# DLRM inference: one of every 26 gathered tiles fetched row by row from two other queues, and interaction products copied in two-bank chunks

## The edit

In every second block from block 3 on (15 blocks), tile 0 is not gathered by GpSimd. Its 128 row addresses, in bytes, are computed once at the start, turned by small DMAs into a row of `direct_at` for each of the 15 turns, loaded into registers, and each of the 128 rows is fetched by a DMA of 512 bytes: 72 by SP, in three batches of 24 registers, and 56 by ScalarE, in seven batches of 8 between its copies. The fetches run a pair or two ahead, into two halves of a buffer `direct`. Beside this a block's products are formed in two chunks of eight groups over two PSUM banks instead of five chunks, and VectorE alone copies them, 16 copies a chunk; only in the last block does ScalarE still copy its half. The top layers share one PSUM bank. `table_rows` moves within VectorE's program.

```diff
+ROW_BYTES = 4 * P
+SP_ROWS = 72
+SP_LOAD = 24
+ACT_LOAD = 8
+DIRECT = 0
...
-    groups_per_bank = BANK // (QUADS * FIELDS)
...
+    per_bank = BANK // (QUADS * FIELDS)
+    wide = 2 * per_bank
+    p_chunks = [(0, wide), (wide, 2 * wide)]
...
-        p_bank = [pb(f"p_bank{i}", [P, BANK]) for i in range(3)]
-        top1_bank = pb("top1_bank", [P, BANK])
+        p_wide = [pb(f"p_wide{i}", [P, 2 * BANK]) for i in range(2)]
+        top_bank = pb("top_bank", [P, BANK])
...
+            def direct_rows(turn, half, name, reuse):
+                if reuse:
+                    sp.wait_ge(s_trans, NT * (2 * turn - 1) + 1)
+                    sp.nop(nofuse=True)
+                for r0 in range(0, SP_ROWS, SP_LOAD):
+                    with ExitStack() as held:
+                        regs = [held.enter_context(sp.register(f"{name}{half}_{r0 + k}")) for k in range(SP_LOAD)]
+                        sp.load(regs, direct_at[:, bass.ds(turn, 1), r0:r0 + SP_LOAD].rearrange("a t p -> a (t p)"))
+                        for k in range(SP_LOAD):
+                            at = sp.snap(regs[k], donate=True, min_val=0, max_val=(FIELDS * VOCAB - 1) * ROW_BYTES)
+                            sp.dma_start(direct[r0 + k:r0 + k + 1, half, :].bitcast(U8),
+                                         table_bytes[bass.ds(at, ROW_BYTES)].rearrange("(a n) -> a n", a=1)
+                                         ).then_inc(s_direct_sp[half], 16)
...
+            with sp.Fori(1, PAIRS // 2 - 1) as u:
+                direct_rows(2 * u, 1, "sp_loop", True)
+                direct_rows(2 * u + 1, 0, "sp_loop", True)
...
-                gather_block(2 * i + 1, 1, True)
+                gather_block(2 * i + 1, 1, True, [k for k in range(GATHERS) if k != DIRECT])
...
+            def ahead(i, half, part, first):
...
+                    act.load(regs, direct_at[:, bass.ds(i, 1), r0:r0 + ACT_LOAD].rearrange("a t p -> a (t p)"))
+                    for k in range(ACT_LOAD):
...
+                        act.dma_start(direct[r0 + k:r0 + k + 1, half, :].bitcast(U8),
+                                      table_bytes[bass.ds(at, ROW_BYTES)].rearrange("(a n) -> a n", a=1)
+                                      ).then_inc(s_direct_act[half], 16)
...
-                if not first:
-                    products_kept(2 * i - 1, 1, 3)
-                    products_kept(2 * i - 1, 1, 4)
+                ahead(i, half, 0, first)
                 vectors(2 * i, 0, 1)
+                ahead(i, half, 1, first)
                 vectors(2 * i, 0, 2)
-                products_kept(2 * i, 0, 0)
-                products_kept(2 * i, 0, 1)
+                ahead(i, half, 2, first)
                 vectors(2 * i, 0, 3)
...
-                for to, at in pieces(par, m, range(QUADS // 2)):
+                for to, at in pieces(par, m, range(QUADS)):
                     last = nc.vector.tensor_copy(to, at)
...
+                    if half is not None and k == DIRECT:
+                        pe.wait_ge(s_direct_sp[half], 16 * SP_ROWS * fetched)
+                        pe.wait_ge(s_direct_act[half], 16 * ACT_ROWS * fetched)
+                        at = direct[:, half, :]
...
-                if m >= 3 or not first:
-                    pe.wait_ge(s_dots_v, same_bank_before(b, m))
-                    pe.wait_ge(s_dots_a, same_bank_before(b, m))
+                if not first:
+                    pe.wait_ge(s_dots_v, NP * (b - 1) + m + 1)
```

More of the change, by code:

```diff
@@ L8 @@
 U32 = mybir.dt.uint32
+U8 = mybir.dt.uint8
 ALU = mybir.AluOpType
@@ L39, in dlrm_kernel @@
     t_last = [(0, 4), (4, 8), (8, 10), (10, 12), (12, GATHERS)]
-    p_last = [0, 1, 2, 3, 4]
+    p_last = [(0, 4), (4, 8), (8, 12), (12, 14), (14, 16)]
     def segments(k0, k1):
@@ L53, in segments @@
         return got
-    groups_per_bank = BANK // (QUADS * FIELDS)
[L58 to L66, removed]
-    NP = len(p_chunks)
-    assert all(QUADS * FIELDS * g1 <= P * t_last[c][1] for c, (_, _, g1) in zip(p_last, p_chunks))
+    per_bank = BANK // (QUADS * FIELDS)
+    wide = 2 * per_bank
+    p_chunks = [(0, wide), (wide, 2 * wide)]
+    p_need = [-(-QUADS * FIELDS * g1 // P) for _, g1 in p_chunks]
+    p_need = [next(c for c, (_, k1) in enumerate(t_chunks) if k1 >= need) for need in p_need]
+    NP = len(p_chunks)
+    assert 2 * wide * QUADS == BLOCK and NT == 4 and p_need == [1, 3]
+    assert all(QUADS * FIELDS * g1 <= P * k1 and g1 - g0 <= per_bank for (_, k1), (g0, g1) in zip(t_last, p_last))
+    TURNS = PAIRS - 1
+    ACT_ROWS = P - SP_ROWS
+    assert SP_ROWS % SP_LOAD == 0 and ACT_ROWS == 7 * ACT_LOAD and PAIRS % 2 == 0
     with ExitStack() as ctx:
@@ L84, in dlrm_kernel @@
         tw1_pair = sb("tw1_pair", [P, RUN, TOP1])
-        index_sb = sb("index_sb", [P, (1 + BLOCKS) * GATHERS], I32)
+        index_sb = sb("index_sb", [P, (1 + BLOCKS) * GATHERS + 2 * TURNS], I32)
         xT_sb = first_sb[:, 0:SAMPLES]
@@ L104, in dlrm_kernel @@
         rows = sb("rows", [P, 2, GATHERS], U32)
+        direct_wrap = sb("direct_wrap", [P, TURNS])
+        direct_clip = sb("direct_clip", [P, TURNS])
+        direct_row = sb("direct_row", [P, TURNS])
+        direct_byte = sb("direct_byte", [P, TURNS], I32)
+        direct_at = sb("direct_at", [1, TURNS, P], I32)
+        direct = sb("direct", [P, 2, EMB])
         gathered = sb("gathered", [P, 2, GATHERS, EMB])
@@ L135, in dlrm_kernel @@
         s_rows = sem("s_rows")
+        s_direct_math = sem("s_direct_math")
+        s_direct_byte = sem("s_direct_byte")
+        s_direct_first = sem("s_direct_first")
+        s_direct_at = sem("s_direct_at")
+        s_direct_sp = [sem(f"s_direct_sp{h}") for h in range(2)]
+        s_direct_act = [sem(f"s_direct_act{h}") for h in range(2)]
         s_gather = [[sem(f"s_gather{p}_{k}") for k in range(GATHERS)] for p in range(2)]
@@ L153, in dlrm_kernel, with last_bank, last_pieces @@
         out_row = out.rearrange("(a s) o -> a (s o)", a=1)
-        HEAD = (1 + 2) * GATHERS
-        def same_bank_before(b, m):
-            return NP * b + m - 2 if m >= 3 else NP * (b - 1) + (m + 4 if m + 3 < NP else m + 1)
+        table_bytes = emb.rearrange("f v d -> (f v d)").bitcast(U8)
+        IDX = GATHERS + 2 * TURNS
+        HEAD = IDX + 2 * GATHERS
+        B_LAST = BLOCKS - 1
         def pieces(par, m, samples):
-            _, g0, g1 = p_chunks[m]
+            g0, g1 = p_chunks[m]
             s0, s1 = BLOCK * par + QUADS * g0, BLOCK * par + QUADS * (g1 - 1) + 1
-            view = p_bank[m % 3][:, 0:(g1 - g0) * QUADS * FIELDS].rearrange("p (q j g) -> p q j g", j=QUADS, g=FIELDS)
+            view = p_wide[m].rearrange("p (b x) -> p b x", b=2)[:, :, 0:per_bank * QUADS * FIELDS]
+            view = view.rearrange("p b (q j g) -> p b q j g", j=QUADS, g=FIELDS)
+            for j in samples:
+                for q, (lo, hi) in enumerate(runs):
+                    to = dots[QUAD * q:QUAD * q + FIELDS, 0:hi - lo, s0 + j:s1 + j:QUADS]
+                    yield (to.rearrange("p g (b q) -> p b q g", b=2), view[QUAD * j:QUAD * j + FIELDS, :, :, j, lo:hi])
+        def last_bank(m):
+            return p_wide[m // 2 % 2][:, BANK * (m % 2):BANK * (m % 2 + 1)]
+        def last_pieces(m, samples):
+            g0, g1 = p_last[m]
+            s0, s1 = BLOCK + QUADS * g0, BLOCK + QUADS * (g1 - 1) + 1
+            view = last_bank(m)[:, 0:(g1 - g0) * QUADS * FIELDS].rearrange("p (q j g) -> p q j g", j=QUADS, g=FIELDS)
             for j in samples:
@@ L178, in _ @@
             sp.dma_start(tw1_pair[:], pair_weights).then_inc(s_pair, 16)
+            sp.wait_ge(s_direct_byte, 1)
+            with nc.allow_non_contiguous_dma("one column of 128 addresses becomes one row"):
+                sp.dma_start(direct_at[:, 0, :], direct_byte[:, 0:1]).then_inc(s_direct_first, 16)
+                for t in range(1, TURNS):
+                    sp.dma_start(direct_at[:, t, :], direct_byte[:, t:t + 1]).then_inc(s_direct_at, 16)
+            def direct_rows(turn, half, name, reuse):
[11 more added lines that the diff above has]
+                                         ).then_inc(s_direct_sp[half], 16)
+            sp.wait_ge(s_direct_first, 16)
+            direct_rows(0, 1, "sp_first", False)
+            sp.wait_ge(s_direct_at, 16 * (TURNS - 1))
+            direct_rows(1, 0, "sp_second", False)
+            with sp.Fori(1, PAIRS // 2 - 1) as u:
+                direct_rows(2 * u, 1, "sp_loop", True)
+                direct_rows(2 * u + 1, 0, "sp_loop", True)
+            direct_rows(TURNS - 1, 1, "sp_last", True)
             most = SAMPLES - PAIR
@@ L192, in _, with gather_block @@
                                     pattern=[[-1, P]], channel_multiplier=1).then_inc(s_ident, 1)
-            def gather_block(b, par, reuse):
+            def gather_block(b, par, reuse, tiles=range(GATHERS)):
                 pool.wait_ge(s_rows, b + 1)
@@ L198, in gather_block @@
                     pool.nop(nofuse=True)
-                for k in range(GATHERS):
```

(186 more changed lines are left out.)

4 lines of the change are left out of this document (2 added, 2 removed).

## The program it belongs to

```python
h = relu(dense_x @ bw1 + bb1)
x_bottom = relu(h @ bw2 + bb2)                      # 2048 x 128
sparse_embs = emb_tables[field_idx, sparse_x]       # 2048 x 26 rows of 128 f32 (512 bytes each)
combined = concatenate([x_bottom[:, None, :], sparse_embs], axis=1)   # 2048 x 27 x 128
interactions = einsum('bfd,bgd->bfg', combined, combined)
x_int = interactions[:, rows, cols]                 # upper triangle, 351 products per sample
t = relu(concatenate([x_bottom, x_int], axis=-1) @ tw1 + tb1)
t = relu(t @ tw2 + tb2)
return sigmoid(t @ tw3 + tb3)
```

## Where the time went without the edit

| | before |
|---|---|
| median of 3 runs | 539.38 us (539.38 to 539.88) |
| profiled execution | 540.06 us, span 538.1 us |
| POOL (GpSimd) busy | 394.1 us (73%), 422 instructions |
| PE (TensorE matmul) busy | 395.5 us (73%) |
| ACT (ScalarE) busy | 324.8 us (60%) |
| DVE (VectorE) busy | 286.8 us (53%) |
| granted TensorE clock, mean | 0.673 of full speed |
| packets of the gathers' DMA queue | 13312, 27.29 MB, 19.1% of 16 engines' span |

### Profiler output for the unedited kernel

How to read it: one execution, slowest core, us unless ns; L and a number is a source line. 1 busy time by engine, 2 the same in 40 slices (tenths; PEclk the granted TensorE clock), 3 DMA queues, 4 the chain that set the end, 5 groups by cost and what they waited for, 6 DMA issues and landing times.

```text
span 538.1 us, 8632 instructions
## 1 busy us (share of the span) xinstructions
PE 395.5 (73%) x1888; PEld 314.8 (58%) x1888; DVE 286.8 (53%) x1459; ACT 324.8 (60%) x1621; POOL 394.1 (73%) x422
## 2 busy tenths in 40 slices
PE   2767668686777876778776787767867777696875
PEld 1656556574656665557654675546656665475755
DVE  2354755546474454655547464454754547555464
ACT  1464866647676565765647666465765647656484
POOL 6777777777777777777777777777777777777770
PEclk9975868566685756857577576765768556675656
DMA  3212121111211221222121212211112112111120
GB/s 111 53 52 54 54 56 51 53 54 54 52 51 54 54 53 50 54 54 53 49 54 54 53 49 54 54 54 49 53 54 54 50 52 54 54 51 51 54 55 1
DMA packets 13928, 28.44 MB, mean 53 GB/s; under 512 B 6863, under 2 KB 7120, under 8 KB 13905
## 3 DMA queue, kind: packets, MB, share of 16 engines
q0 software_dynamic: 13312, 27.29, 19.1%
q1 hardware_dynamic: 606, 1.04, 0.7%
HBM read 28.29 MB, written 0.01 MB: 53 GB/s over the span
## 4 chain that ended last, share of the span: by engine, by line
POOL 66%; issue 29%; PE 1%; ACT 1%; DMA 1%; POOLq 1%; DVE 0%
POOL gathered L200 66%; DMA gathered<-in_emb,rows 1%; ACT dots L224 1%; PE top_bank L417 1%; PE p_bank L403 0%; POOLq L206 0%; POOLq L70 0%; PE t_bank L384 0%; DVE dots L343 0%; DVE vecs L341 0%; POOLq L198 0%; POOLq L195 0%; PE top_bank L425 0%; PE top_bank L430 0%; DVE top L303 0%
## 5 line engine op out<-in xcount | busy, mean ns | idle before, releaser
L200 POOL DMA_INDIRECT gathered<-in_emb,rows x416 | 393.5, 946 | 128.6 <-issue 126.5
L316 DVE COPY dots<-p_bank 26x28 f32<-26x28 f32 (+3 forms) x1280 | 240.4, 188 | 139.5 <-PE p_bank L403 121.7
L224 ACT COPY dots<-p_bank 26x28 f32<-26x28 f32 (+3 forms) x1280 | 242.5, 189 | 62.8 <-PE p_bank L403 47.1
L384 PE MATMUL t_bank<-ident,gathered 128*128 128x128 f32 x416 | 150.2, 396 | 133.0 <-DMA gathered<-in_emb,rows 131.5
L403 PE MATMUL p_bank<-vecs 128*128 128x104 f32 x1024 | 193.4, 353 | 1.1 <-ACT vecs L216 1.1
L384 PEld LDWEIGHTS t_bank<-ident,gathered 128*128 128x128 f32 x416 | 74.1, 186 | 196.9 <-DMA gathered<-in_emb,rows 189.6
L403 PEld LDWEIGHTS p_bank<-vecs 128*128 128x128 f32 x1024 | 176.3, 261 | 10.3 <-issue 6.1
L216 ACT COPY vecs<-t_bank 128x494 f32<-128x494 f32 (+4 forms) x323 | 76.9, 303 | 142.2 <-PE t_bank L384 140.9
L417 PE MATMUL top_bank<-dots,tw_pair 128*128 128x128 f32 x224 | 49.5, 412 | 1.4 <-ACT dots L224 1.4
L417 PEld LDWEIGHTS top_bank<-dots,tw_pair 128*128 128x128 f32 x224 | 48.6, 326 | 1.7 <-DVE dots L316 1.7
L303 DVE TENSOR_SCALAR top<-top_bank,square_sb 128x128 f32<-128x128 f32 x16 | 5.6, 350 | 74.0 <-PE top_bank L417 74.0
(11 more groups left out here) (17 smaller groups left out, 31.8 us busy)
## 6 DMA issues: line engine op xcount, KB each, us to landing
gathered<-in_emb,rows POOLq DMA_INDIRECT x416, 2.5
tw_pair<-in_pair_weights SPq DMA_DIRECT2D x1, 448.0 KB, 4.4
square_sb<-in_square SPq DMA_DIRECT2D x1, 227.5 KB, 3.1
index_sb<-in_index SPq DMA_DIRECT2D x1, 195.0 KB, 3.1
first_sb<-in_first SPq DMA_DIRECT2D x1, 117.0 KB
index_sb<-in_index SPq DMA_DIRECT2D x1, 19.5 KB, 1.6
probabilities<-prob SPq DMA_DIRECT2D x1, 7.5 KB
probabilities<-prob SPq DMA_DIRECT2D x1, 0.5 KB
```

Of the source, the lines that this page charges most:

```text
L200: nc.gpsimd.indirect_dma_start(gathered[:, par, k, :], None, table, bass.IndirectOffsetOnAxis(rows[:, par, k:k + 1], 0)).then_inc(s_gather ...
L224: last = nc.scalar.copy(to, at)
L316: last = nc.vector.tensor_copy(to, at)
L384: last = nc.tensor.transpose(t_bank[c % 2][:, (k - k0) * P:(k - k0 + 1) * P], gathered[:, par, k, :], ident[:])
```

## Forecast, written ahead of the run

The prediction took GpSimd's gathers, 1.25 us apart, to bound the kernel: 539.4 us less 18.8 us for 15 gathers gives 520.6 us, plus about 1 us for a rougher tail, so 521.5 us, range 519 to 546.

## Timing with the edit

The edit cost 6.9% of the run time.

| | before | changed |
|---|---|---|
| median | 539.61 us (539.38 to 539.88, 4 runs) | 577.16 us (572.61 to 581.01, 4 runs) |
| profiled execution | 540.06 us, span 538.1 us | 572.61 us, span 570.7 us |
| gathers: busy + idle before them | 393.5 + 128.6 us | 378.5 + 176.0 us |
| granted TensorE clock, mean | 0.673 | 0.707 |

The ratio is 1.0692 (95% interval 1.0614 to 1.0771): the changed kernel is 37.5 us slower. Its profiled execution is the fastest of the four and lies 32.6 us above that of before. One of the 13 runs of the kernel before that stood beside the later experiments took 588.89 us, in a slower state of the chip; no median or ratio here uses it.

What follows compares the result with a forecast made beforehand.

Steps and rivals of the forecast that it cites:

- GpSimd bounds the kernel, 1.25 us a gather: GpSimd's chain: gathers and their issue, 66% and 29% of the span, keep 416 gathers 1.25 us apart without a gap.
- 15 gathers less take 18.8 us away: GpSimd's chain: 15 gathers taken out at 1.25 us each save 18.8 us; a pair then lasts 31.25 us.
- TensorE only follows: TensorE sets no pace; gathers only wait for a block two earlier, with some 16 us of slack.
- SP and ScalarE have time for their fetches: Row issues at 0.26 us: SP needs 19 us and ScalarE 15 us a pair of 31.25 us, so both fit.
- The strongest way to the other side: Register-address issue with its load costs clearly more than 0.26 us; at 0.48 us a row, some 553 us; slower given 0.27.
- Batches of eight delay ScalarE's copies, but slack hides it: ScalarE's vector copies come 2 to 4 us later, within some 16 us of slack before the gathers.
- VectorE needs some 19 us a pair: VectorE: 64 copies of 56 columns at an estimated 250 ns are 16 us; with other work some 19 us a pair.

## Looking back

### Why the prediction was wrong

I forecast 521.5 us (519 to 546), and 577.2 us was measured, on the slower side.

**GpSimd bounds the kernel, 1.25 us a gather: right for the kernel before, not for the changed one.** The pace held: in the changed kernel a gather takes 944 ns with 0.30 us to the next wherever nothing holds it. But there GpSimd's gathers wait in each of 15 pairs for a chain through TensorE and VectorE, and that sets the period.

**15 gathers less take 18.8 us away: right as a term, but not the whole sum.** In the changed kernel the gathers' own time fell as forecast (401 in place of 416), and at the same time GpSimd waited 58.1 us for VectorE's row numbers, against 2.1 us before.

**"TensorE only follows": the step that failed.** I took GpSimd to wait for nothing but the transposes of a block two earlier, with some 16 us of slack. It has a second wait, for the row numbers, and the diff moves their computation (`table_rows`) for odd blocks from the end of the pair ahead to a place behind the bottom layer's relu of the same pair. The sum gave this move no term: three instructions of 0.17 us, within an engine that had room. In a program that runs in order, an instruction's place sets what it waits for. There the row numbers stand behind the products of the last odd block (16 matmul instructions a half, 1.8 to 3.5 us in all) and VectorE's copies of them (16 a half, 3.9 us), 14 matmul instructions of the top layer (2.6 to 3.4 us), the bottom layer and its relu. This closes a loop from one odd block's gathers through TensorE and VectorE to the next one's, 34.1 us in the pair from 229.3 to 263.4 us, where 31.25 us was forecast.

That this is the main cause is shown from both sides. The whole change with the row numbers moved directly behind the copies took 529.2 us in place of 577.2: the late place costs 48.0 us. The kernel before, with nothing changed but the row numbers put late, took 565.8 us, 26 us more. With the row fetches left out of the changed kernel and all tiles gathered by GpSimd, the late place costs 57.3 us (597.6 against 540.3 us). A single move explains more than the whole loss.

The same move costs 26 us with the old product chunks and 57.3 us with the new ones, though the new chunks alone cost next to nothing (540.3 against 539.5 us with the row numbers early). The chains say why: with the old chunks the top layer starts as soon as TensorE has transposed a tile of the next even block, with the new ones it waits for 16 products and 16 copies by VectorE first. Which part of that is the width of the chunks, which VectorE as the only copier and which the shared bank of the top layers, no run separates.

**SP and ScalarE have time for their fetches: right, but only just for SP.** The strongest way to the other side that I named was their issues, and it was not the cause. In the changed kernel SP waited 42.6 us in all for buffers to come free, and TensorE never waited for a fetched row, so SP kept ahead. The price was mis-sized, though: at 0.26 us a row the sum had SP busy for 19 us a pair. With the row numbers early, SP issued 1080 rows in 451.0 us and waited only 3.2 us of it: 0.41 us a row, or 29.9 us of the 31.25 us that a pair has. ScalarE issued batches of 8 in 2.6 to 3.0 us, each behind a register load of 0.7 us. Leaving out the fetches of both engines and giving GpSimd the 15 gathers back made the changed kernel 20.4 us slower, about the 18.8 us of those gathers. The Trainium skill (Trainium Kernel Development and Optimization, Key Constraints) says that DMAs issued from several engines share the same DMA engines, and that using more of them "only saves the sequencer's issue time". The traces agree. The gain is GpSimd's issue time (529.2 us with the fetches against 540.3 us without, row numbers early in both), and the transfers do meet: the gathers' median time to landing was 2.5 us in the kernel before, 2.6 us with 1920 small DMAs beside them in the changed kernel, and 2.8 us in the same kernel with the row numbers early. The tile through whose landing the chain to a late odd block runs took 2.9 to 3.3 us in 12 of 15 pairs, and at most 2.6 us in 14 of 15 once ScalarE's 840 DMAs were left out.

**Batches of eight delay ScalarE's copies, but slack hides it: half right.** With the row numbers early, ScalarE's fetches cost 4.2 us (529.2 us with them, 524.9 us with one plain DMA by SP in their place), where I had allowed 1 us for everything. So without the failed step the kernel would still have been 7.7 us above the 521.5 us forecast. About 4 us above 521 us stay even with ScalarE's fetches gone. Three waits of GpSimd for transposes, 3.6 us in all, show in that kernel's profile; I did not follow them further.

**VectorE needs some 19 us a pair: right.** A copy of 56 columns was put at 250 ns and took 244 ns, and VectorE was busy 18.3 and 18.5 us in two periods of 34 us. That there is room in an engine says nothing of when its results are there.

### What to carry to other kernels

Before costing a move within one engine's program, list for every instruction that moves who waits for it and what stands ahead of it in its new place; here the place of three 0.17 us instructions on the feed of the bounding engine was worth more (48.0 us) than the 18.8 us of work taken off that engine. Results that feed the bounding engine's next block belong directly behind the last thing that they truly need, here the copies that prove the old row numbers read, and work that waits for other engines goes behind them. If a feed must be early and its buffer is still in use, another buffer is the other way out; that was not tried.

### What the runs showed of the hardware

TensorE's clock showed in the time where TensorE was in the loop. The same 16 instructions took 3.47 us at a granted clock of 0.50 (1.2 GHz) and 1.91 us at 1.00 (2.4 GHz), and GpSimd's wait behind them was 4.47 us in place of 2.75 us. The kernel before, paced by GpSimd, had mean granted clocks of 0.664 to 0.697 in the runs beside the experiments and took 539.2 to 540.9 us, but for the one of 588.89 us, whose clock was 1.00. The changed kernel spread over 572.61 to 581.01 us in four runs. That the clock makes this spread is not shown: the mean clock does not order the runs (577.63 us at 0.678, 581.01 us at 0.699).

The instruction of a DMA of one row at an address in a register was no dearer than one with a fixed address: 214 ns (ScalarE) and 225 ns (SP), against 260 ns for SP's store of the probabilities. What surrounds it nearly doubles the price of a row. A load of 24 registers from `direct_at` took SP 1.59 us and one of 8 took ScalarE 0.72 us, a move comes ahead of each DMA, and in all a row cost 0.41 us on SP. Shortest, median and longest of one line's instructions, in ns:

```profile
L232 SPq MOVE direct<-in_emb x1080: 29/29/38, 16.3 to 505.9; - x180
L232 SPq DMA_DIRECT2D direct<-in_emb x1080: 224/225/314, 16.4 to 506.0; - x180
L305 ACTq DMA_DIRECT2D direct<-in_emb x840: 213/214/521, 12.0 to 525.0; - x168
L229 SPq TENSOR_LOAD <-direct_at x45: 1579/1590/1951, 14.3 to 496.6; - x45
L302 ACTq TENSOR_LOAD <-direct_at x105: 717/724/1018, 11.1 to 521.6; - x105
```

SP's fetches with the row numbers early (start, us; then its wait for buffers: us, times, longest):

```profile
16.41 451.00 SPq L232 DMA_DIRECT2D direct<-in_emb  x1080
```

```profile
SPq L225 <- PE t_bank L495: 3.2, 1, 3.2
```

And each such DMA of 512 bytes was two packets: ScalarE's queue shows 1680 packets for 840 of them.

```profile
q10 hardware_dynamic: 1680, 0.43, 0.3%
```
